# Second attention: the gate's logits at the end of the slot, in another PSUM bank, one tile distance nearer

**Profile.** The page is one execution under the profiler, slowest core; times in us unless marked ns, Lnnn a source line. Parts: engine busy times, 40 slices in busy tenths (PEclk is TensorE's granted clock), DMA queues, the critical chain, the costliest instruction groups (busy, mean ns, idle before and its releaser), DMA issues. The chain is left out here.

```text
span 1566.4 us, 22001 instructions
## 1 busy us (share of the span) xinstructions
PE 1301.1 (83%) x6723; PEld 1006.5 (64%) x6724; DVE 790.1 (50%) x1587; ACT 598.9 (38%) x1150; POOL 539.1 (34%) x625
## 2 busy tenths in 40 slices
PE   6999997329999999877478988888899627999996
PEld 3455455326766666534367877777788527999996
DVE  4574745552222222224367557666766264666662
ACT  2333321001211212123245556555556315576552
POOL 2110100002222222120657666666665603342321
PEclk9999998559999999987689999999999867999998
DMA  5000000752122221100101111111110134353300
GB/s 155 3 1 27 25 3 27 259 179 60 57 63 60 60 67 57 50 1 0 34 21 41 48 38 51 51 42 44 51 45 31 54 137 155 122 174 110 106 16 6
DMA packets 71618, 99.04 MB, mean 63 GB/s; under 512 B 13781, under 2 KB 58453, under 8 KB 71161
## 3 DMA queue, kind: packets, MB, share of 16 engines
q1 hardware_dynamic: 59065, 65.71, 12.6%
q0 software_dynamic: 11648, 32.14, 6.9%
q10 hardware_dynamic: 832, 0.26, 0.1%
HBM read 67.74 MB, written 31.46 MB: 63 GB/s over the span
## 5 line engine op out<-in xcount | busy, mean ns | idle before, releaser
L1444 POOL TENSOR_TENSOR a1m_rstd<-a1m_var,a1m_power 128x18 f32<-128x18 f32 x39 | 126.7, 3248 | 120.7 <-DVE a1m_var L1747 120.7
L1546 PE MATMUL a_y_ps<-a_vwo,a1m_eT 128*128 128x256 f32 x640 | 143.4, 379 | 0.0
L1073 ACT ACTIVATE e_hT<-e_hT_ps 128x512 f32<-128x512 f32 x72 | 43.5, 604 | 249.0 <-PE e_hT_ps L1029 248.9
L1051 PE MATMUL e_y_ps<-e_w,e_hT 128*128 x576 | 133.5, 385 | 0.0
L1037 PE MATMUL e_h_ps<-e_w,e_xT 128*128 x288 | 132.0, 602 | 0.9 <-ACT e_xT L1067 0.9
L1546 PEld LDWEIGHTS a_y_ps<-a_vwo,a1m_eT 128*128 128x128 f32 x640 | 119.1, 190 | 14.9
L1051 PEld LDWEIGHTS e_y_ps<-e_w,e_hT 128*128 128x128 f32 x576 | 106.5, 190 | 15.4
L1751 DVE TENSOR_REDUCE a1m_mx<-a_s_ps 128x12 f32<-128x924 f32 x32 | 35.9, 1121 | 148.7 <-PE a_s_ps L1534 148.7
L1963 PE MATMUL e_y_ps<-e_w_hi,e_hT_hi 128*128 128x256 f32 x320 | 92.5, 289 | 12.8 <-DVE e_hT_lo L2094 12.8
L1103 DVE TENSOR_TENSOR e_y<-e_y_ps,e_b_b 128x256 f32<-128x256 f32 x72 | 30.6, 425 | 143.7 <-PE e_y_ps L1051 143.7
L1097 DVE TENSOR_TENSOR e_h<-e_h_ps,e_b_b 128x512 f32<-128x512 f32 x72 | 49.8, 692 | 97.6 <-PE e_h_ps L1037 97.6
(11 more groups left out here) (265 smaller groups left out, 3085.5 us busy)
## 6 DMA issues: line engine op xcount, KB each, us to landing
x_sb<-in_L_ffn_w_dram SPq DMA_DIRECT2D x16, 1024.0 KB, 8.1
y_scratch<-e_y SPq DMA_DIRECT2D x72, 128.0 KB, 1.8
xn_scratch<-a0m_xn SPq DMA_DIRECT2D x4, 1024.0 KB, 4.5
e_w<-in_L_ffn_W_dram SPq DMA_DIRECT2D x2, 2048.0 KB, 10.4
e_w<-in_L_ffn_W_dram SPq DMA_DIRECT2D x4, 1024.0 KB, 14.9
xm_scratch<-a1m_xn SPq DMA_DIRECT2D x32, 128.0 KB, 1.7
xm_scratch<-x_sb SPq DMA_DIRECT2D x32, 128.0 KB, 1.8
out_dram<-x_sb SPq DMA_DIRECT2D x32, 128.0 KB, 1.9
```

The lines of the kernel that those rows point to most:

```text
L1051: last = pe.matmul(y_ps[:, b, 0:D], hT[:, b, j * P:(j + 1) * P], w2[:, j, es[b], :], start=(j == 0), stop=(j == HC - 1))
L1444: pool.tensor_tensor(rstd[:, b, :], var[:, b, :], power[:], ALU.pow).then_inc(rstd_ready, 1)
L1546: last = pe.matmul(y_ps[:, t % 2, 0:D], eT[:, j, :], vwo[:, n, j, :], start=(j == 0), stop=(j == JT - 1))
```

**Old kernel.**

| | before |
|---|---|
| median of 3 runs | 1566.28 us (1561.99 to 1567.38) |
| time of the profiled execution | 1568.16 us |
| span of its profile | 1566.4 us |
| PE busy | 1301.1 us, 83% |
| DVE busy | 790.1 us, 50% |
| ACT busy | 598.9 us, 38% |
| POOL busy | 539.1 us, 34% |
| first and last copy of the logits (L1634) | 859.4 and 1248.6 us |
| PE busy, 875 to 889 us | 12.27 of 14.00 us, granted clock 1.00 |

**Reference program.**

```python
q = layernorm((layernorm(x) @ Wq).reshape(B, N, 16, 64), q_gamma, q_beta)
k = layernorm((ctx @ Wk).reshape(B, 77, 16, 64), k_gamma, k_beta)
attn = softmax(einsum('bhnd,bhmd->bhnm', q, k) / 8)
x = x + (attn @ v).reshape(B, N, 1024) @ Wo + bo
logits = einsum('td,ed->te', layernorm(x), gate_w)      # 8 experts
...
```

**Change tried.** The logits leave their place between the turnings of the queries and of the softmax, and become the last operation of the slot on PE, and the last copy of the slot on ACT. They use bank 1 in place of bank 2, and are those of tile k-3, whose `x2` is turned in the same slot just ahead of the output, in place of tile k-4.

```diff
-            ORDER = [("xT", 0, 4, 2), ("qT", 0, 2, 0), ("qT", 1, 2, 1), ("z", 0, -4, 2), ("eT", 0, 0, 0),
-                     ("eT", 1, 0, 1), ("q", 0, 4, 2), ("eT", 2, 0, 0), ("q", 1, 4, 1), ("x2", 0, -3, 0)]
+            ORDER = [("xT", 0, 4, 2), ("qT", 0, 2, 0), ("qT", 1, 2, 1), ("eT", 0, 0, 0),
+                     ("eT", 1, 0, 1), ("q", 0, 4, 2), ("eT", 2, 0, 0), ("q", 1, 4, 1), ("x2", 0, -3, 0), ("z", 0, -3, 1)]
...
 # PE
                         turn_q(n, k, k + 2, 0)
                         turn_q(n, k, k + 2, 1)
-                    if has(n, k - 4):
-                        logits(n, k, k - 4)
                     if has(n, k):
                         turn_e(n, k, k, 0)
...
                     if has(n, k):
                         output(n, k, k)
+                    if has(n, k - 3):
+                        logits(n, k, k - 3)
...
 # ACT
                         take_qT(n, k + 2, 1)
-                    if has(n, k - 4):
-                        take_z(n, k - 4)
                     if has(n, k):
                         take_e(n, k, 0)
...
                     if has(n, k):
                         take_y(n, k)
+                    if has(n, k - 3):
+                        take_z(n, k - 3)
```

**Estimate beforehand.** The prediction took the TensorE-VectorE loop through `xT_lo`, 14.05 us a slot, to bound the second attention. 24 slots gaining 1.0 us each gave 1566.3 - 24 = 1542 us, range 1536 to 1554 us.

**After the run.** The edit saved 1.3% of the run time.

| | before | after |
|---|---|---|
| median | 1564.83 us (1561.99 to 1567.38) | 1544.43 us (1541.16 to 1547.4) |
| ratio | | 0.987, 95% interval 0.9836 to 0.9903 |
| span of the profiled execution | 1566.4 us | 1539.8 us |

A forecast was written before the change was run, and what follows sets the result against it.

The forecast's parts named there:

- What bounds the stage: Second attention: a loop between TensorE and VectorE through score maxima, `xT_lo`, projection and scores sets the slot of 14.05 us.
- What the move takes out: On TensorE between `xT_lo` and the query projection: logits and turnings, 1.26 us, leave; a slot gains at most 1.3 us.
- The logits' 0.44 us ahead of the next turnings, and the new bank: TensorE's next slot: turned queries' copies end at 1018.74, projection starts near 1019.25, gaining about 1.0 us; bank 1 costs nothing.
- which ends at 1018.89: VectorE's `xT_lo` in the slot: its end was kept at 1018.89, with the projection still waiting for it.
- The step that was missing: the clock: Second attention, k = 4 to 27: 24 slots gain 1.0 us each from 14.05 us; no clock term was given.
- The other side: Bank 1, freed by ScalarE's last copy, closes the loop: slots 0.5 us longer, 1578 us; slower by over 0.3%: chance 0.05.

**Why the prediction was right in its sum and wrong in two of its steps.**

The second attention repeats a slot, one step of its pipeline, for each tile of 128 tokens. In it VectorE takes the maxima of the scores and later subtracts `xT_lo`, the low part of the transposed x; the query projection on TensorE needs `xT_lo`, and the next maxima need the projection. That is the loop.

The main cause: the logits and eight turnings (transposes) of the softmax stood on TensorE between `xT_lo` and the query projection, and TensorE stood idle 1.8 us a slot ahead of them. Moving the logits to the end of the slot shortened the loop from 14.05 to 13.54 us a slot, and took away the idle time that had let TensorE's clock fall. The stage became 21.2 us shorter (433.4 to 412.2 us from first to last maxima): 8.6 us are the clock's, by the kernel before with three matmuls that nothing reads in the idle time (424.8 us), and the other 12.6 us are the loop's. The kernel went from 1564.8 to 1544.4 us; 1542 were forecast.

- **What bounds the stage.** The prediction named the loop of maxima, exponentials, `xT_lo`, projection and scores. Right: in the kernel before, matmuls that nothing reads, put into TensorE's idle time (six instructions, 1.46 us), left the slot at 14.06 us and the wait for `xT_lo` at 0.48 us, so TensorE's own work didn't set the slot. With 14 such instructions TensorE was busy all the time and its work did set it, 15.06 us.
- **What the move takes out.** It said 1.26 us of logits and turnings leave the way from `xT_lo` to the projection. Right: after, the projection began 0.15 us behind the end of `xT_lo` (1001.49 to 1001.64), where it was 1.41 us (1018.89 to 1020.30).
- **The logits' 0.44 us ahead of the next turnings, and the new bank.** It said that the chain over ScalarE's copies of the queries would then close the loop about 1.0 us earlier, and that bank 1 costs nothing. This chain was sized rightly: with GpSimd's addition moved ahead of its gathers, where nothing but this chain was waited for, the slot was 12.98 us, 1.07 us under 14.05. With the logits at the end in their old bank and of the old tile the kernel took 1546.3 us with slots of 13.54 to 13.56 us, so the bank and the tile had no measurable part.
- **The step that failed: "which ends at 1018.89".** The prediction kept the end of `xT_lo` where it was in the slot, so that 24 slots would gain 1.0 us each. It came 0.78 us later against the maxima (8.01 instead of 7.23 us), because VectorE's two combining operations ahead of it, which add the experts' gathered rows to x, took 1.70 instead of 0.91 us. GpSimd's chain starts from VectorE's variances, which come behind `xT_lo`; with 1.26 us less between `xT_lo` and the next maxima, GpSimd's work moved later in the slot. Its addition of y (the attention's output) to x began 6.41 instead of 5.09 us behind the maxima: it had ended 0.17 us before the combining began, and now fell into it. So the term was 0.51 us a slot and not 1.0. With GpSimd's addition put ahead of its gathers the combining took 0.97 us and the kernel 1528.7 us; with `xT_lo` put ahead of the combining the kernel took 1529.3 us. Both have slots of 12.98 us, so this loss is shown, not argued. The Trainium skill, "SBUF — State Buffer", section "Who interferes with whom", states that a VectorE instruction with two SBUF inputs contends with a GpSimd instruction that reads SBUF. The runs agree: both of these operations read two tensors in SBUF, and beside a gather alone the combining kept 0.97 us.
- **The step that was missing: the clock.** The prediction took every slot of before as 14.05 us. Four took 15.6 and one 17.85 us, with TensorE's granted clock at half (1.2 GHz) in a part of them; in one of 15.61 us it was 0.51, behind a stretch in which TensorE had been busy 1.61 of 3.40 us. With three needless matmuls in the idle time of the kernel before (1.46 us) the plain slots stayed at 14.06 us, those of 15.6 us were gone, the clock stayed at 1.00, and the kernel took 1556.5 us instead of 1564.0. The Trainium skill, "TensorE: Matmul & The Clock Gate", section "HAM oscillation — how this bites in real kernels", tells of a kernel whose TensorE waits for DMA in each turn of its loop: the wait makes the gate throttle it again, and the next burst starts cold, every time. These runs agree in part: the projection behind the wait ran at half clock, but only in some slots, and the waits of 1.8 us are shorter than those that the page tells of. That the forecast time came out close was luck: the two errors had opposite signs, 11.4 us too much for the loop (24 instead of 12.6) and 8.6 us left out for the clock.
- **The other side.** The chain by which it could have been slower, bank 1 freed last by ScalarE, did not close the loop: after the change TensorE waited only for the copied queries (0.52 us) and `xT_lo` (0.35 us), not for the logits' copy. That copy ended at 998.61, just behind the turned x (998.59) and not ahead of it as foreseen, but the turned x doesn't use bank 1.

What isn't settled is which slots the half clock picks. Of the slots with the wait of 1.8 us four had it, four or five slots apart, and the others, with the same wait and the same 1.61 of 3.40 us busy, ran at full clock; the fifth, of 17.85 us, was the first with logits and had a longer wait, 2.55 us.

**What to carry to other kernels.**

Idle time of TensorE inside a loop can cost more than the wait itself, as its clock can fall behind it: look in the profile for slots that are longer than their neighbours and for a granted clock under 1 in them, and count them in the gain of a change that removes the wait. When a loop is shortened at one place, list for each other engine which event starts its chain and where its operations then fall in the slot. If VectorE and GpSimd come to read two SBUF tensors each at the same time, both can slow down, as they did here (0.91 to 1.70 us and 0.72 to 0.98 us); move one, or keep such an operation off the way to what TensorE waits for.

**What the runs showed of the hardware.**

- Matmuls that nothing needs, 1.46 us of them in a wait of 1.8 us, made the kernel 7.5 us faster (8.6 us in the stage) by keeping the granted clock at 1.00 in the stage instead of 0.97.
- VectorE's `scalar_tensor_tensor` on 128x256 fp32 took 0.91 us for two beside nothing, 0.97 us beside a gather of GpSimd, and 1.70 us where GpSimd's addition on 128x256 fp32 ran in their midst; that addition went from 0.72 to 0.98 us.
- A 128x256 fp32 matmul ran as two instructions of some 0.22 us each (seven matmuls: 14 instructions in the 3.03 us until the next matmul began).
